# Half-matrix copies by DMA inside SBUF, late routing marks in two passes, and a reordered gather queue in a fused attention and expert kernel

## The diff under test

The first halves of the first matrices of tiles 2 to 8 are no longer copied by DVE but by seven DMA transfers inside SBUF, issued by SP behind its last attention transfer: even tiles into a half of `wqk_b` (whose other half now holds the late marks), odd tiles into `w1_now`. The late numbers are found in two passes of 16 chunks, each with 12 chunks marked by DVE and 4 by ACT, instead of one pass of 32 by DVE. On POOL the gathers of tiles 4 and 5 stand earlier, and `late_places` stands behind gather 5. At the start the constants are split in two transfers, Wq, Wk and Wv are three, the last sixth of `wmod` moves from ACT's queue to SP's, and waits are split to match. The core of the diff, with the parts on the split waits at the start left out:

```diff
@@ -165,6 +165,9 @@
 LATE_IN = TA - 4
+BY_DMA = range(2, TA)
+MARKED = 12
+LATE_PASSES = ((range(0, 12), range(16, 20)), (tuple(range(12, 16)) + tuple(range(20, 28)), range(28, 32)))
 EARLY = NA * P // B
@@ -271,6 +274,7 @@
         w1_now = w[:, NM]
+        w1_ahead = wqk_b[:, 1].rearrange("p i m k d -> p (i m k d)").rearrange("p (i h f) -> p i h f", i=2, h=DK)
         w1_other = wqk_b[:].rearrange("p b i m k d -> p (b i m k d)").rearrange("p (i c) -> p i c", i=2)
@@ -456,6 +464,17 @@
             return piece(w[:, bass.ds(m, 1), part, :].rearrange("p a c -> p (a c)"), i)
+
+        def first_half_of(n):
+
+            if n in BY_DMA and n % 2 == 0:
+                return w1_ahead, w1_ahead
+            now = w1_now.rearrange("p i (h f) -> p i h f", h=DK)
+            return now[:, :, :, 0:F // 2], now
+
+        def copies_of_w1(n, i):
+
+            return 2 * n + i + 1 - len([k for k in BY_DMA if k <= n])
@@ -496,14 +515,18 @@
                     if n == 1:
-                        sp.dma_start(cst[:], consts).then_inc(s_const, 16)
-                        sp.dma_start(wqkv_sb, wqkv).then_inc(s_wqkv, 16)
+                        sp.dma_start(cst[:, 0:P], consts[:, 0:P]).then_inc(s_const, 16)
+                        sp.dma_start(wqkv_sb[:, 0], wqkv[:, 0]).then_inc(s_wq, 16)
+                        sp.dma_start(wqkv_sb[:, 1], wqkv[:, 1]).then_inc(s_wk, 16)
+                        sp.dma_start(wr_sb[:], wr).then_inc(s_wr, 16)
+                        sp.dma_start(wqkv_sb[:, 2], wqkv[:, 2]).then_inc(s_wqkv, 16)
                         sp.dma_start(bqkv_sb[:], bqkv).then_inc(s_wqkv, 16)
-                        sp.dma_start(wr_sb[:], wr).then_inc(s_wr, 16)
                     if n == 3:
...
                         sp.dma_start(wv_rows_sb, wv_rows).then_inc(s_wvr, 16)
+                        sp.dma_start(wmod_sb[:, :, 5 * D:6 * D], wmod[:, :, 5 * D:6 * D]).then_inc(s_cmod[2], 16)
+                        sp.dma_start(cst[:, 2 * P:NCONST], consts[:, 2 * P:NCONST]).then_inc(s_rest, 16)
@@ -526,7 +549,16 @@
             sp.wait_ge(s_wlo, NM)
-            sp.wait_ge(s_ids, 2)
+            sp.wait_ge(s_routed, 1)
+            sp.wait_ge(s_qkp, NCH)
+            for n in BY_DMA:
+                if n > 2:
+                    sp.wait_ge(s_hp, 2 * (n - 2) + 1)
+                m = sp.value_load(tile_matrix[0:1, n:n + 1], min_val=0, max_val=NM - 2)
+                sp.dma_start(first_half_of(n)[0],
+                             w[:, bass.ds(m + 1, 1)].rearrange("p a i (h f) -> p (a i) h f", h=DK)[:, :, :, 0:F // 2]
+                             ).then_inc(s_w1_ahead[n % 2], 16)
+            sp.wait_ge(s_ids, 3)
             sp.wait_ge(s_routed, 2)
@@ -690,18 +722,18 @@
             gather(3)
+            pool.wait_ge(s_o, NCH)
+            gather(4)
             second_deviations(NCH // B - 1)
...
             modulate(NCH - 4, 0, NCH // B - 2)
+            constants_of(3)
             modulate(NCH - 3, 1, NCH // B - 2)
-            pool.wait_ge(s_o, NCH)
-            gather(4)
-            constants_of(3)
-            late_places()
             pool.wait_ge(s_sx[0], 16 * (NCH // B))
...
             gather(5)
+            late_places()
             modulate(NCH - 2, 0, NCH // B - 1)
@@ -907,6 +940,22 @@
                                scale=slot_early[:, n:n + 1]).then_inc(s_gpart, 1)
+
+            def marks(which):
+
+                these = LATE_PASSES[which][1]
+                act.wait_ge(s_minus, 1)
+                if which > 0:
+                    act.wait_ge(s_ids, 2)
+                for i, n in enumerate(these, MARKED):
+                    last = act.activation(in_slot[:, i, :], con("slot_no"), ACT.Abs,
+                                          bias=minus_slot[:, n - 16:n - 15])
+                last.then_inc(s_distance, 1)
+                act.wait_ge(s_distance, which + 1)
+                for i, n in enumerate(these, MARKED):
+                    last = act.activation(in_slot[:, i, :], in_slot[:, i, :], ACT.Relu,
+                                          bias=con("token_code")[:, n:n + 1], scale=minus_code[:, n - 16:n - 15])
+                last.then_inc(s_act_bits, 1)
@@ -925,6 +974,8 @@
                         second_norm(NCH - 1, NCH // B - 1, 1)
+                    if it[0] in (LATE_IN - 2, LATE_IN - 1):
+                        marks(it[0] - LATE_IN + 2)
                     early_gate(it[0])
@@ -1462,6 +1517,19 @@
                 hop(dve.tensor_copy(slot_f, slot_i.bitcast(I32)))
+                dve.tensor_scalar(minus_code, con("token_code")[:, NCH // 2:NCH], -1.0, None, ALU.mult)
+                dve.tensor_scalar(minus_slot, slot_f[:, NCH // 2:NCH], -1.0, None, ALU.mult).then_inc(s_minus, 1)
+
+            def late_marks(which, first, last):
+
+                if which > 0:
+                    dve.wait_ge(s_ids, 2)
+                for i in range(first, last):
+                    n = LATE_PASSES[which][0][i]
+                    ins = dve.tensor_scalar(in_slot[:, i, :], slot_no16, slot_f[:, n:n + 1],
+                                            con("token_code")[:, n:n + 1], ALU.is_equal, ALU.mult)
+                    if i % MARKS == MARKS - 1:
+                        ins.then_inc(s_bits, 1)
@@ -1530,6 +1598,8 @@
+                if i == 0 and n in BY_DMA:
+                    return
                 if i == 1:
@@ -1596,18 +1666,19 @@
                     late_slots()
-                    mark_slots(in_slot, slot_f, 0, 8)
+                    late_marks(0, 0, 8)
                 if n == 3:
                     late_tiles()
-                    mark_slots(in_slot, slot_f, 8, 16)
+                    late_marks(0, 8, 12)
                 if n == 4:
-                    mark_slots(in_slot, slot_f, 16, NCH)
+                    late_marks(1, 0, 12)
                 if n == LATE_IN:
...
-                alone(dve, (s_hp, 2 * n - 1))
+                if n not in BY_DMA:
+                    alone(dve, (s_hp, 2 * n - 1))
                 copy_w1(matrix_of[n], n, 0)
@@ -1915,15 +1987,18 @@
-            def late_numbers():
-
+            def late_numbers(which):
+
+                by_vector, by_scalar = LATE_PASSES[which]
                 pe.wait_ge(s_gb_sb, 1)
                 pe.wait_ge(s_hot, 2)
-                for n in range(NCH):
-                    if n % MARKS == 0:
-                        pe.wait_ge(s_bits, NA // MARKS + n // MARKS + 1)
-                    last = pe.matmul(bank["kv1"][:, 0:TB], in_slot[:, n, :], in_tile[:, n], start=(n == 0),
-                                     stop=(n == NCH - 1))
+                for i, n in enumerate((*by_vector, *by_scalar)):
+                    if i == len(by_vector):
+                        pe.wait_ge(s_act_bits, which + 1)
+                    elif i % MARKS == 0:
+                        pe.wait_ge(s_bits, (NA + 12 * which + i) // MARKS + 1)
+                    last = pe.matmul(bank["kv1"][:, 0:TB], in_slot[:, i, :], in_tile[:, n],
+                                     start=(which == 0 and i == 0), stop=(which == 1 and i == 15))
                 last.then_inc(s_ids, 1)
@@ -1975,17 +2050,21 @@
                     for i, name in enumerate(("qk", "va")):
-                        pe.wait_ge(s_w1, 2 * n + i + 1)
+                        if i == 0 and n in BY_DMA:
+                            pe.wait_ge(s_w1_ahead[n % 2], 16 * (n // 2 if n % 2 == 0 else (n - 1) // 2))
+                        else:
+                            pe.wait_ge(s_w1, copies_of_w1(n, i))
                         need(pe, s_ha, 2 * n + i - 1)
...
                             for w1, t0, t1 in sides_of(n):
+                                by_row = first_half_of(n)[1] if i == 0 and w1 is w1_now else w1.rearrange(
+                                    "p i (h f) -> p i h f", h=DK)
                                 for q, (a, b) in enumerate(parts):
                                     for h in range(DK):
-                                        at_w = h * F + f * P
                                         last = pe.matmul(bank[name][:, (f % 4) * P + t0:(f % 4) * P + t1],
-                                                         w1[:, a, at_w:at_w + P], tok_parts[:, r % 4, b, h, t0:t1],
+                                                         by_row[:, a, h, f * P:(f + 1) * P], tok_parts[:, r % 4, b, h, t0:t1],
                                                          start=(q == 0 and h == 0), stop=(q == 2 and h == DK - 1))
@@ -2016,8 +2095,8 @@
                         late_ranks()
-                    if n == LATE_IN - 1:
-                        late_numbers()
+                    if n in (LATE_IN - 2, LATE_IN - 1):
+                        late_numbers(n - LATE_IN + 2)
```

More of the change, by code:

```diff
@@ L57 @@
 _at = 0
-for _name, _n in (("ident", P), ("before", P), ("ones", P), ("slot_no", P), ("tile_no", TA + 1), ("late_no", TB), ("weight8", NE),
+for _name, _n in (("ident", P), ("ones", P), ("before", P), ("slot_no", P), ("tile_no", TA + 1), ("late_no", TB), ("weight8", NE),
```

(30 more changed lines are left out.)

## What the kernel has to compute

```python
h = _layernorm(x) * (1 + ca) + sa
x = x + ga * attention(h)            # decayed running state, relu q and k, division by q.z
h = _layernorm(x) * (1 + cb) + sb
logits = h @ Wr.T + br
expert_idx = argmax(logits)
hid = relu(einsum('td,efd->etf', h, W1) + b1)
y = einsum('etf,edf->etd', hid, W2) + b2
x = x + gb * y[expert_idx, token]
```

## The kernel as it stood

| | us |
|---|---|
| median of 3 runs | 443.0 |
| lowest and highest | 440.56, 443.2 |
| the profiled execution's own time | 441.3 |
| its span in the profile | 439.5 |
| PE busy | 411.4 (94%) |
| DVE busy | 370.7 (84%) |
| ACT busy | 309.8 (71%) |
| POOL busy | 272.4 (62%) |
| PE in the chain that ended last | 72% of the span |
| DVE in that chain | 12% of the span |
| granted TensorE clock, mean | 0.99 of full speed |

### One profiled run, no edit

One profiled execution on the slowest core, in us unless ns is written; L12 is line 12 of the kernel. 1 busy time (PEld: TensorE's weight loads), 2 busy tenths in 40 slices (PEclk: granted clock), 3 DMA queues, 4 the chain that ended last, 5 costly groups with the idle time before them and its releaser, 6 DMA issues.

```text
span 439.5 us, 14448 instructions
## 1 busy us (share of the span) xinstructions
PE 411.4 (94%) x4702; PEld 369.5 (84%) x4702; DVE 370.7 (84%) x1023; ACT 309.8 (71%) x775; POOL 272.4 (62%) x456
## 2 busy tenths in 40 slices
PE   7989899999999999887969789999999999999993
PEld 3989789999999888774858678999899999999993
DVE  3878999999999999999689998887877867867773
ACT  1557899999999889865665557777567557557770
POOL 2022688888888788747768457776646646645342
PEclk9999999999999999999989999999999999999997
DMA  8824356555555564302123123422412412220000
GB/s 280 279 99 139 139 163 195 171 170 180 170 170 169 168 199 131 130 26 84 50 70 103 50 61 98 147 75 79 144 47 69 159 41 73 66 62 28 25 21 27
DMA packets 23495, 50.06 MB, mean 114 GB/s; under 512 B 4347, under 2 KB 16892, under 8 KB 20864
## 3 DMA queue, kind: packets, MB, share of 16 engines
q1 hardware_dynamic: 17856, 34.98, 24.2%
q0 software_dynamic: 4608, 12.59, 9.4%
q10 hardware_dynamic: 960, 1.57, 1.0%
HBM read 34.45 MB, written 13.11 MB: 108 GB/s over the span
## 4 chain that ended last, share of the span: by engine, by line
PE 72%; DVE 12%; POOL 4%; DMA 4%; issue 4%; ACT 1%; POOLq 1%; DVEq 0%; ACTq 0%
PE ps_o L1965 18%; PE ps_va L1987 9%; PE ps_qk L1987 9%; PE ps_qk L1866 8%; PE ps_o L1821 5%; PE ps_kv L1828 5%; PE ps_va L1875 4%; PE ps_va L1849 3%; PE ps_o L1817 3%; DMA w<-in_wmod 2%; PE ps_k L1965 2%; DVE wqk_b L1205 2%; DMA arena<-token_rows,slot_token 2%; PE ps_k L1839 1%; PE ps_x L1731 1%
## 5 line engine op out<-in xcount | busy, mean ns | idle before, releaser
L1965 PE MATMUL ps_o<-w,arena 128*128 x840 | 100.0, 275 | 3.4 <-DVE arena L1511 2.2
L1965 PEld LDWEIGHTS ps_o<-w,arena 128*128 128x128 f16 x840 | 80.2, 99 | 15.7 <-issue 6.4
L888 ACT ACTIVATE arena<-ps_qk,arena 128x128 f32<-128x128 f32 (+1 forms) x132 | 37.4, 366 | 48.3 <-PE ps_qk L1987 43.7
L1511 DVE TENSOR_TENSOR arena<-arena 128x512 f16<-128x512 f32 (+1 forms) x66 | 48.3, 732 | 26.4 <-ACT arena L897 26.2
L742 POOL TENSOR_TENSOR arena<-arena 128x256 f32<-128x256 f32 x35 | 34.7, 991 | 43.4 <-DVE arena L1679 43.2
L748 POOL DMA_INDIRECT out_rows<-arena,slot_token x36 | 39.4, 1095 | 31.5 <-POOL arena L742 28.1
L1537 DVE COPY w<-w 128x2048 f16 x72 | 52.4, 728 | 4.0 <-PE ps_qk L1987 2.5
L1987 PE MATMUL ps_va<-arena,w 128*128 128x128 f16 (+1 forms) x864 | 53.5, 217 | 0.0
L897 ACT ACTIVATE arena<-arena 128x512 f16<-128x512 f32 (+1 forms) x72 | 45.0, 625 | 12.0 <-DVE arena L1521 9.9
L1987 PE MATMUL ps_qk<-arena,w 128*128 128x128 f16 (+1 forms) x864 | 53.0, 216 | 0.3 <-ACT arena L888 0.3
L1154 DVE SCALAR_TENSOR_TENSOR w<-w,w_scale 128x512 f16<-128x512 f32 x64 | 52.4, 822 | 0.1
(11 more groups left out here) (288 smaller groups left out, 902.0 us busy)
## 6 DMA issues: line engine op xcount, KB each, us to landing
w<-in_w_raw SPq DMA_DIRECT2D x16, 1024.0 KB, 5.4
token_rows<-arena SPq DMA_DIRECT2D x64, 128.0 KB, 2.9
arena<-in_x SPq DMA_DIRECT2D x32, 128.0 KB, 2.3
wqk_b<-w SPq DMA_DIRECT2D x3, 1024.0 KB, 4.8
b_sb<-in_b2b SPq DMA_DIRECT2D x1, 1024.0 KB, 5.1
w<-in_wmod ACTq DMA_DIRECT2D x1, 768.0 KB, 8.4
w<-in_wqkv SPq DMA_DIRECT2D x1, 768.0 KB, 8.2
arena<-token_rows,slot_token POOLq DMA_INDIRECT x36, 3.5
```

Source lines behind the costliest of these rows:

```text
L888: last = act.activation(hid[:, f, 0:tokens(n)], bank[("qk", "va")[h]][:, (f % 4) * P:(f % 4) * P + tokens(n)], ACT.Relu, bias=consts_now[: ...
L1511: dve.tensor_tensor(hid_parts[of], whole, hi, ALU.subtract).then_inc(s_hlo, 1)
L1965: last = pe.matmul(y[:, 0:D], hid_parts[:, r % 2, b, f, :], w[:, bass.ds(m, 1), a, f * D:(f + 1) * D].rearrange("p a d -> p (a d)"), start ...
```

## Expected

PE sets the pace from tile 9; in tiles 2 to 8 a late transfer holds it, tile 8's second half 6.5 us later. Less 0.8 for the start, plus 0.3 for waits: 443.0 + 6.0 = 449.0 us, range 444.5 to 454.0.

## Measured

New time over old: 1.0182, so slower.

The changed kernel takes 449.75 us (median of 4 runs, 449.54 to 449.93) against 443.0 us before: a ratio of 1.0182, with a 95% interval of 1.0157 to 1.0207. The runs of the kernel before fall into two groups, 440.56 to 441.41 and 442.62 to 443.21 us, so each ratio here is an estimate over all runs and can differ by up to 0.3% from the quotient of the medians (1.015 here). The change makes the kernel slower, as the whole interval lies above 1; whether it is slower by 2% is not decided. The span of its profiled execution is 447.8 us, 8.3 us more than the 439.5 us before.

The account below looks back on a forecast made before the run.

Parts of the forecast that it names:

- The end of the modulations: Last modulation on POOL, which the last h2 store awaits: POOL's work up to there unchanged, gather 5 filling idle time, end 233.0 us.
- From the end of the modulation to TensorE's start: Ahead of tile 2: store and issue about 0.9 us, 512 KB transfer about 3.5 us, so PE starts at 237.4 us.
- From there on DVE is ahead: From tile 2's delayed start, DVE is ahead and PE runs at its own pace, 5.53 us per tile.
- 1.6 + 33.2 + 1.2 + 1.7: PE, us: to tile 2's second half; six tiles to tile 8's; late numbers' matmuls; lowered clock. Tile 8's second half at 275.1.
- The lowered clock: PE after the stall ahead of tile 2: running at a lowered clock adds 1.7 us.
- The start: Kernel start: less data ahead of the modulation weights gives back about 0.8 us.
- The other side: Modulations end early enough or transfer lands by 219.8: tile 2 unheld, about 437 us; chance of over 1% faster 0.10.
- the small waits: Allowance of another 0.3 us for new small waits, place not given.

## Looking back

### Why the prediction was right, and which of its steps missed

The time was forecast as 449.0 us, slower, and 449.75 us was measured. The main cause of the loss is the one that was named. The DMA transfer that brings the first half of tile 2's matrix stands in SyncE's program behind the last attention store, which waits for the last modulation on GpSimd. TensorE therefore stood still for 18.18 us ahead of tile 2, which started at 236.63 us instead of 219.79. Issuing the transfers of tiles 2 to 4 ahead of those stores, with nothing else changed, brought the time from 449.75 to 436.71 us, 13.0 us less and below the kernel before. That the number came within 0.8 us is partly luck, as errors of its steps cancelled.

- **The end of the modulations, put at 233.0 us, was at 230.23.** The prediction took GpSimd's work up to there as unchanged. That fits the kernels in which VectorE stayed busy: without any transfer, with transfers from tile 4 on, and with the transfers issued early, the modulations ended at 232.84, 232.79 and 232.81 us. The faster start is in all three, so it does not explain the 2.6 us between them and the changed kernel, where VectorE ran out of work at 225.66. There GpSimd's operations took less time: the last four 128x256 ones took 0.72 us each, where they took 0.85 to 1.17 without transfers and 0.94 to 1.17 before.
- **From the end of the modulation to TensorE's start, put at 0.9 + 3.5 = 4.4 us, took 6.4 us** (230.23 to 236.63): 1.7 us to the issue of the transfer and 4.7 us from there. The landing of this transfer has no record; three of the same size took 3.3 to 4.6 us. This and the point above offset each other: 237.4 us was forecast for the start of tile 2, and 236.63 came.
- **"From there on DVE is ahead" was wrong.** VectorE's work for tile 2 and after, the late marks among it, stands in its program behind tile 2's own results, so it did nothing from 225.66 to 241.79 us (16.13 us of idle time) and then had everything still to do. From tile 2's first matmul to tile 8's second half 37.7 us were forecast (1.6 + 33.2 + 1.2 + 1.7), and 277.02 - 236.63 = 40.4 us were measured, 2.7 us more. Read from the trace, against 5.53 us for a tile the steps to the second halves of tiles 5, 7 and 8 took 1.76, 0.80 and 0.62 us more; 0.40 of the first are matmuls of the late numbers, which took 0.8 us in all and not 1.2. Ahead of the first a second-layer block waited 0.81 us for VectorE's split of the hidden rows. In each of the three steps a block ran in two parts, with a gap of 0.2 to 0.5 us where the program loads the number of the next tile's matrix; the profile names no releaser for the gaps. VectorE had no idle time over 0.6 us from 241.79 to 268 us. No run was made that moves its work alone.
- **The lowered clock was sized about right at 1.7 us.** The granted clock was 0.61 of full speed from 220 to 242 us, a mixture of its two levels of 1.2 and 2.4 GHz. Tile 2's first 24 matmuls took 2.72 us where 24 at the full clock take 1.50, and the next 24 took 2.04 us. That is 1.8 us together. The Trainium skill, "TensorE: Matmul & The Clock Gate", section "What's actually happening", gives 1.2 GHz as the clock after idling; this trace agrees, with a granted clock of 0.50 of full speed between 227 and 236 us.
- **The start gave about 1.3 to 1.5 us, not 0.8.** With the split input transfers alone the kernel before took 439.89 us instead of 441.41. In its trace the 768 KB of modulation weights landed after 6.9 us instead of 8.4, the first projection of the attention started at 28.68 us instead of 29.94, and tile 8's second half came 1.33 us sooner.
- **The other side, 437 us if nothing held tile 2, was sized well.** The changed kernel with only the order of the issues moved took 436.71 us.

The forecast of the time was nearer than that of the work. Tile 8's second half was forecast 6.0 us later than before, the start and the small waits counted in (275.1 - 0.8 + 0.3 = 274.6), and was 8.5 us later. The missing 2.4 us are the 2.7 us more behind tile 2's start, plus the 0.5 us that the sum took off for the start and the small waits, less the 0.8 us by which tile 2 started sooner than forecast. The 443.0 us that the forecast started from is a median of three runs between 440.56 and 443.2 us; 21 later runs of the kernel before have a median of 441.41, and against these the change costs 8.3 us, as the spans say (447.8 - 439.5). So a base that was 1.6 us too high hid most of this error.

What moving the copies to DMA is worth when it is issued in time can be read from two kernels that differ only in the copies (and the early issues): 440.49 us with copies by VectorE, 436.71 us with transfers, so 3.8 us. About 0.5 us of it can be the clock, an estimate: the runs with copies took 439.92 to 440.63 us at a mean granted clock of 0.992 or more and 440.45 to 441.0 us at 0.987 to 0.990. The earlier gather of tile 4's rows and the two passes of marks gained nothing together: with them and the faster start the kernel took 440.49 us, with the faster start alone 439.89. Before, TensorE waited 3.88 us for that gather; without transfers that wait is gone, but second-layer blocks waited for VectorE for 2.11 and 2.28 us instead, tile 2's second half waited 1.30 us for ScalarE, and tile 8 came at 268.39 us instead of the 268.55 of the kernel before, in spite of the faster start.

### What to carry to other kernels

SyncE issued its transfers in program order in every trace here, so a new transfer inherits every wait that stands ahead of it: the same transfer went out at 231.90 us behind the held stores and at 207.69 ahead of them. Before placing one at the end of a loop, read in the trace when the last issue of that loop went out, not when the transfer's own inputs are ready. If a stage's prefetch needs to start while stores of the stage before are still held, put it ahead of those stores, where its own waits are met sooner than theirs. An engine that is relieved of work gains nothing during a stall when its next work waits for the stalled engine: VectorE stood idle for 16.13 us here.

### What the runs showed of the hardware

GpSimd took different times for the same 128x256 float operation, and they went with what VectorE did beside it. The two groups of it in the kernel before and in the kernel after, from 216 to 236 us (duration in ns, least, median, greatest):

```profile
L653 POOL TENSOR_TENSOR arena<-arena,mod_rows_sb x4: 736/1058/1172, 216.9 to 231.7; 128x256 f32<-128x256 f32 x4
L655 POOL TENSOR_TENSOR arena<-arena,mod_rows_sb x4: 1055/1092/1312, 217.7 to 233.0; 128x256 f32<-128x256 f32 x4
```

```profile
L685 POOL TENSOR_TENSOR arena<-arena,mod_rows_sb x4: 717/722/728, 216.7 to 228.7; 128x256 f32<-128x256 f32 x4
L687 POOL TENSOR_TENSOR arena<-arena,mod_rows_sb x4: 721/722/1055, 217.5 to 229.5; 128x256 f32<-128x256 f32 x4
```

In the kernel after VectorE was idle from 227 to 231 us, and the last four of these operations, which ran then, took 0.72 us each. Before, the same four ran from 229.68 to 234.09 us and took 0.94 to 1.17, with VectorE busy for 4.35 of the 5 us from 231 to 236. With all else of the change kept and VectorE making the copies again, it was busy for 4.89 of the 5 us from 227 to 232, and the four took longer again:

```profile
228.75 0.91 POOL L685 TENSOR_TENSOR arena<-arena,mod_rows_sb 128x256 f32<-128x256 f32 x1
229.73 0.85 POOL L687 TENSOR_TENSOR arena<-arena,mod_rows_sb 128x256 f32<-128x256 f32 x1
230.54 1.17 POOL L685 TENSOR_TENSOR arena<-arena,mod_rows_sb 128x256 f32<-128x256 f32 x1
231.79 1.05 POOL L687 TENSOR_TENSOR arena<-arena,mod_rows_sb 128x256 f32<-128x256 f32 x1
```

No run was made for this alone. The Trainium skill, "SBUF — State Buffer", section "Who interferes with whom", says that GpSimd and some VectorE instructions share a pair of ports that one of them holds for a whole instruction; these durations agree with it in that they are longer only where VectorE is busy; that a port is held is not seen in them. It matters for estimates: an operation measured next to a busy VectorE is shorter once VectorE stalls.
